# Loading x in ten pieces and computing a turn's PSUM addresses together, in a graph layer on one core

**Trace summary.** One profiled execution on the slowest core, in us unless ns is written; L12 is line 12 of the kernel. 1 busy time (PEld: TensorE's weight loads), 2 busy tenths in 40 slices (PEclk: granted clock), 3 DMA queues, 4 the chain that ended last, 5 costly groups with the idle time before them and its releaser, 6 DMA issues.

```text
span 814.7 us, 32068 instructions
## 1 busy us (share of the span) xinstructions
PE 740.5 (91%) x11366; PEld 712.2 (87%) x11367; DVE 719.1 (88%) x2349; ACT 490.0 (60%) x998; POOL 413.1 (51%) x410
## 2 busy tenths in 40 slices
PE   4798999999999999999999887989898987899995
PEld 3597988899999999999999787989898986888895
DVE  8899999999999999999996398989898988788885
ACT  1254666666666666666567653555555552788776
POOL 3065667777777777777777102000000001788883
PEclk9999999999999999999999999999999999999999
DMA  6365685566665666655664877999999980012112
GB/s 210 111 212 172 204 191 196 191 200 200 215 229 204 208 203 225 217 200 206 214 214 149 274 230 225 281 284 282 287 281 284 280 273 1 27 51 64 52 64 64
DMA packets 75740, 156.30 MB, mean 192 GB/s; under 512 B 11563, under 2 KB 51756, under 8 KB 75576
## 3 DMA queue, kind: packets, MB, share of 16 engines
q1 hardware_dynamic: 58808, 102.33, 41.7%
q0 software_dynamic: 16896, 53.54, 18.2%
HBM read 95.47 MB, written 60.37 MB: 191 GB/s over the span
## 4 chain that ended last, share of the span: by engine, by line
PE 47%; DVE 37%; issue 7%; ACT 4%; POOL 3%; DMA 2%; SPq 1%; DVEq 0%; ACTq 0%; POOLq 0%
PE ps L831 27%; DVE onehot L1199 18%; PE ps L767 9%; DVE perm L1104 6%; PE ps L893 5%; DVE pre L1238 2%; DVE attr_buf L1019 2%; DVE attr_buf L1013 2%; POOL h_low L613 2%; DMA out<-z 2%; ACT h_high L711 1%; DVE stats L1263 1%; DVE z L1258 1%; PE ps L758 1%; PE ps L784 1%
## 5 line engine op out<-in xcount | busy, mean ns | idle before, releaser
L585 POOL DMA_INDIRECT sorted_rows<-payload,idx x264 | 300.5, 1138 | 143.2 <-ACT payload L634 63.3
L831 PE MATMUL ps<-attr_buf,perm 128*128 128x198 bf16 x3168 | 305.1, 254 | 1.1 <-ACT attr_buf L627 1.1
L634 ACT CAST payload<-ps 128x792 bf16<-128x792 f32 x264 | 213.3, 832 | 146.0 <-PE ps L831 141.5
L831 PEld LDWEIGHTS ps<-attr_buf,perm 128*128 128x128 bf16 x3168 | 290.8, 97 | 6.4 <-issue 1.4
L1104 DVE TENSOR_SCALAR perm<-place_of,pos 128x512 bf16<-128x512 int16 x792 | 245.7, 368 | 9.4 <-PE ps L831 6.9
L1199 DVE TENSOR_SCALAR onehot<-node_of,sup 128x256 bf16<-128x256 int16 x903 | 197.5, 291 | 41.6 <-PE ps L893 23.7
L893 PE MATMUL ps<-sup,onehot 128*128 128x64 bf16 (+1 forms) x6192 | 196.2, 193 | 26.9 <-DVE onehot L1199 24.7
L893 PEld LDWEIGHTS ps<-sup,onehot 128*128 128x128 bf16 x6192 | 193.6, 98 | 29.7 <-issue 29.7
L692 ACT ACTIVATE apart<-node_of,sup 128x256 bf16<-128x256 int16 x129 | 65.6, 509 | 98.2 <-PE ps L893 98.1
L604 POOL TENSOR_TENSOR xs<-xs,b_all 125x256 f32<-125x256 f32 x50 | 37.4, 769 | 171.0 <-DMA xs<-in_x 171.0
L767 PE MATMUL ps<-xt,w1x 128*128 128x125 f32 x800 | 99.8, 279 | 0.7 <-ACT xt L639 0.7
(11 more groups left out here) (147 smaller groups left out, 596.3 us busy)
## 6 DMA issues: line engine op xcount, KB each, us to landing
sup<-sorted_rows SPq DMA_DIRECT2D x129, 396.0 KB, 4.0
attr_buf<-in_edge_attr SPq DMA_DIRECT2D x43, 576.0 KB
out<-z SPq DMA_DIRECT2D x25, 224.0 KB
xs<-in_x SPq DMA_DIRECT2D x12, 448.0 KB
x_stage<-in_x SPq DMA_DIRECT2D x47, 112.0 KB
sorted_rows<-payload,idx POOLq DMA_INDIRECT x264
pre<-jump_d SPq DMA_DIRECT2D x1, 1560.0 KB, 10.3
pre<-first_d SPq DMA_DIRECT2D x1, 780.0 KB, 7.1
```

Of the source, the lines that this page charges most:

```text
L585: pool.indirect_dma_start(out=sorted_rows, out_offset=bass.IndirectOffsetOnAxis(ap=idx[:, n:n + 1], axis=0), in_=payload[s][:, :], in_offs ...
L634: nc.scalar.copy(payload[s][:, :].rearrange("p (r w) -> p r w", w=PART), slots_p[s % PSUM_BUFS]).then_inc(s_pay, 1)
L831: last = nc.tensor.matmul(slot_p[s % PSUM_BUFS][r].rearrange("p (h f) -> p h f", f=PLANE), places, parts(a, t * CB + s), start=(t == 0 and ...
```

**Old kernel.**

| what | us |
|---|---|
| median of 3 runs | 819.31 (816.51 to 819.87) |
| the profiled execution | 816.51 |
| its span | 814.7 |
| TensorE matmul busy | 740.5 (91%) |
| VectorE busy | 719.1 (88%) |
| ScalarE busy | 490.0 (60%) |
| GpSimd busy | 413.1 (51%) |
| DMA engines' mean busy share, 580 to 600 and 600 to 620 us | 0.90 and 0.95 |

**Computes.**

```python
sums = segment_sum(edge_attr, src, num_segments=6250)
counts = segment_sum(ones(100000), src, num_segments=6250)
agg = sums / maximum(counts, 1.0)[:, None]
combined = concatenate([x, agg, u[zeros(6250)]], axis=1)
h = relu(combined @ W1 + b1)
out = layernorm(x + h @ W2 + b2, axis=-1)      # no scale or shift, eps 1e-5
```

**Modification.** There are two parts. TensorE's `super_turn` takes all table addresses of a turn ahead of the turn's first matmul, where it took each one just ahead of its own matmuls. SyncE loads x in ten pieces of five columns in turns 1 to 10 (before: twelve of four columns in turns 3 to 14 and one of two columns in turn 15), counts them on five semaphores instead of one, loads the last stage's weights after turn 0 instead of turn 2, and reads the row addresses of turn 0 after it has waited for the sorted rows, not ahead of that.

```diff
-X_TURN = 3
-X_COLS = 4
-X_PIECES = COLS // X_COLS
-X_PIECE = X_COLS * DIM
+X_PIECES = 10
+X_PIECE = COLS * DIM // X_PIECES
+X_PARTS = 5
+X_PART = X_PIECES // X_PARTS
...
-        s_xs = sem("s_xs")
+        s_xs = [sem(f"s_xs{k}") for k in range(X_PARTS)]
...
             sp.wait_ge(s_where_in, 16)
+            sp.wait_ge(s_zero_super, 2 * 16)
+            for s in range(CB):
+                sp.wait_ge(s_sent[s], 16 * CHUNKS)
+
...
-            find_rows(0)
-            sp.wait_ge(s_zero_super, 2 * 16)
-            for s in range(CB):
-                sp.wait_ge(s_sent[s], 16 * CHUNKS)
-
-            super_turn(0, found=True)
-            for m in range(1, X_TURN):
-                super_turn(m)
+            super_turn(0)
             sp.wait_ge(s_pre, COLS + 1)
...
-            with sp.Fori(X_TURN, X_TURN + X_PIECES) as m:
+            for k in range(X_PARTS):
+                with sp.Fori(1 + k * X_PART, 1 + (k + 1) * X_PART) as m:
+                    super_turn(m)
+                    for lo, hi in ((0, XPART), (XPART, NP)):
+                        sp.dma_start(xs[lo:hi, bass.ds(m * X_PIECE - X_PIECE, X_PIECE)],
+                                     x_v[lo:hi, bass.ds(m * X_PIECE - X_PIECE, X_PIECE)]).then_inc(s_xs[k], 16)
+            with sp.Fori(X_PIECES + 1, SUP_TURNS) as m:
                 super_turn(m)
-                for lo, hi in ((0, XPART), (XPART, NP)):
-                    sp.dma_start(xs[lo:hi, bass.ds(m * X_PIECE - X_TURN * X_PIECE, X_PIECE)],
-                                 x_v[lo:hi, bass.ds(m * X_PIECE - X_TURN * X_PIECE, X_PIECE)]).then_inc(s_xs, 16)
-            super_turn(X_TURN + X_PIECES)
-            for lo, hi in ((0, XPART), (XPART, NP)):
-                sp.dma_start(xs[lo:hi, X_PIECES * X_PIECE:COLS * DIM], x_v[lo:hi, X_PIECES * X_PIECE:COLS * DIM]
-                             ).then_inc(s_xs, 16)
             super_turn(SUP_TURNS, SUPER_PAIRS - SUP_TURNS * PAIR_BUFS)
...
-            pool.wait_ge(s_xs, 2 * 16 * (X_PIECES + 1))
+            for k in range(X_PARTS):
+                pool.wait_ge(s_xs[k], 2 * 16 * X_PART)
...
             def super_turn(m, count=BODY):
                 pe.load(table_regs[0:count], where_row[0:1, bass.ds(m * BODY, count)])
+                at = [pe.snap(table_regs[k], min_val=0, max_val=(PAIR_BANKS - 1) * 1024 + (BANK_COLS - 1) * ROW)
+                      for k in range(count)]
                 for k in range(count):
-                    at = pe.snap(table_regs[k], min_val=0, max_val=(PAIR_BANKS - 1) * 1024 + (BANK_COLS - 1) * ROW)
                     pe.wait_ge(s_hot_d, m * BODY + (k + 1))
...
-                                last = nc.tensor.matmul(ps[:, bass.ds(at + h * 512, width)],
+                                last = nc.tensor.matmul(ps[:, bass.ds(at[k] + h * 512, width)],
```

More of the change, by code:

```diff
@@ L106 @@
 assert LOOKS % TURN == 2
-X_TURN = 3
-X_COLS = 4
-X_PIECES = COLS // X_COLS
-X_PIECE = X_COLS * DIM
+X_PIECES = 10
+X_PIECE = COLS * DIM // X_PIECES
+X_PARTS = 5
+X_PART = X_PIECES // X_PARTS
 B2_AHEAD = 3
-assert X_TURN + X_PIECES + 1 == SUP_TURNS
+assert X_PIECES < SUP_TURNS
 STEPS = COLS // 2
@@ L480, in _, with super_turn @@
             sp.wait_ge(s_where_in, 16)
+            sp.wait_ge(s_zero_super, 2 * 16)
+            for s in range(CB):
+                sp.wait_ge(s_sent[s], 16 * CHUNKS)
             row_regs = [sp.alloc_register(f"row_reg{k}") for k in range(PAIR_BUFS)]
-            def find_rows(m, count=PAIR_BUFS):
+            def super_turn(m, count=PAIR_BUFS):
                 sp.load(row_regs[0:count], where_row[0:1, bass.ds(m * PAIR_BUFS + SUPER_COLS * P, count)])
-            def super_turn(m, count=PAIR_BUFS, found=False):
-                if not found:
-                    find_rows(m, count)
                 for k in range(count):
```

**Effect.** The edit cost 0.54% of the run time.

The changed kernel takes 822.88 us (median of 10 runs, 821.01 to 827.47); the kernel before takes 819.27 us beside it (10 runs). The ratio is 1.0054, 95% interval 1.0035 to 1.0073, so the change costs 4.4 us (2.9 to 6.0).

The account below looks back on a forecast made before the run. TensorE's own queue at each turn's head was taken as the bound: 0.62 us a turn over 16 full turns makes 9.8 us, the rest small. It forecast 828.0 us, range 818 to 832, without spelling out the sum.

Parts of the forecast that it names:

- A longer head is paid in full: Head of each table-stage turn: four one-hots are ready by then, so TensorE and VectorE both pay any added head time.
- In-stream address operations are hidden by the queue: Between the table stage's matmuls: TensorE's queue runs ahead and hides address operations there, 41 ns each.
- The strongest rival: Table-stage matmuls: TensorE's queue paces them at 31 ns, each removed operation returns 41 ns; then 819 us; no separate chance given.
- 15 x 41 ns = 0.62 us a turn: Head of each table-stage turn: 15 of 16 address operations move ahead of the first matmul; 16 full turns make 9.8 us.
- I see nothing that gives it back: Table stage: nothing offsets the added 9.8 us, as the turns already pay 31.5 us of "issue" idle.
- The rest of the loads' new order: Table-stage x loads: larger pieces, two turns earlier, called small; landings stay hidden with DMA engines 0.90 to 0.95 busy.
- The b2 additions merely move: GpSimd's first additions of b2 move into the middle of the table stage; GpSimd has time to spare.
- SyncE's later register load is covered by TensorE's longer head: SyncE's first register load comes behind the waits, about 1 us later; TensorE's longer head covers most of that.

**Why the direction was right and the size twice too large.**

**Main cause.** The change made the kernel 4.4 us slower (ratio 1.0054, interval 1.0035 to 1.0073), because taking the 16 PSUM addresses of a turn together puts them behind the register load and ahead of the first matmul, where TensorE and VectorE both stand still. With that part alone the kernel took 825.45 us against 819.93, 6.4 us more by the ratio (4.7 to 8.0; the medians differ by 5.5); idle time ahead of a turn rose from 1.27 to 1.60 us in each of 16 turns. The other part of the change gave 2.4 us back.

- **A longer head is paid in full: right.** The prediction held that four ready one-hots can't bridge it. With eight addresses at the head a turn took 13.40 us, with sixteen 13.61 us, against 13.27 us before.
- **In-stream address operations are hidden by the queue: right.** The strongest rival was that TensorE's queue sets the pace, so that 41 ns come back for each operation taken out of the stream. The 384 matmuls of a turn took 12.00 us with the 16 operations among them and 12.00 us without, so nothing came back; 32 others of the matmuls' own stayed among them in both.
- **15 x 41 ns = 0.62 us a turn: wrong in size, and this is the step that failed.** It took 41 ns, the price of one operation standing alone, for each of 15. The trace after has two fused operations a turn for all 16 addresses, 148 and 180 ns in one turn, so 0.29 us more than one of 41 ns. A turn grew by 0.33 to 0.35 us, and the addresses alone cost 5.6 us by the turns' lengths, where the prediction had 9.8. The 828.0 us forecast lie 1.1 us under that sum (819.3 + 9.8 = 829.1), by no term that the prediction names, and its range, 818 to 832, began below the time before, so that falling into it says little. It gave "slower by over 0.5%" a chance of 0.68; the 0.54% measured lie on that line, with an interval on both sides of it.
- **"I see nothing that gives it back": wrong.** The reason given, 31.5 us of idle time that the turns already pay, doesn't bear on it, and only about 21 us of it (15 x 1.37) lie at the heads of turns; the rest lies in stalls of turns 0 and 2 and at the stage's end. Loading the last stage's weights after turn 0 instead of turn 2 was counted as nothing. Alone it makes the kernel 2.3 us faster (1.1 to 3.4). Before, GpSimd's work on the weights fell into turn 2, and one VectorE operation beside it lasted 3.66 us instead of 0.28; TensorE idled for 3.61 us, its granted clock fell to 0.50, and the turn took 18.57 instead of 13.27 us. Moved to turn 0, the work costs 3.9 us there and saves 5.3. The rest of the loads' new order was rightly called small: with all of it the kernel took 817.73 us, with the weights alone 817.52.
- **The b2 additions merely move: right.** They lengthened turn 15 by about 2 us before and lengthen turn 10 by 1.8 us now. With the loads' new order alone, turns 10 and 11 paid 3.2 us in the profiled execution, where the granted clock fell to 0.69 behind the additions.
- **SyncE's later register load is covered by TensorE's longer head: it costs nothing, but not for that reason.** From the start of the matmuls that clear the tables to the stage's first matmul it took 1.92 us before and 2.26 us after, and 2.27 us with the addresses alone, where SyncE's load was not moved. With the load moved and TensorE's head as short as before it took 1.91 us, so there was nothing to cover.

The sum by what was measured is 5.6 - 2.3 = 3.3 us from the turns' lengths and the weights, or 6.4 - 2.4 = 4.0 us from the two parts' times, against 4.4 measured (3.6 by the medians).

Why the stall in turn 0 grows from 0.18 us to 2.65 to 2.97 us when the weights are loaded there stays open. A late fetch of instructions is the likeliest cause (the traces show a packet of an instruction queue 2.2 to 2.9 us ahead of the end of each such stall), but no run delayed or advanced that packet by itself.

**What to carry to other kernels.**

Where an engine starts a loop turn with a register load, count what its queue does between that load and the first real instruction: it was paid in every turn here, while the same operations between matmuls cost nothing (12.00 us with and without them). Don't price a batch of register operations by the duration of a single one; after a regrouping they may be fused. Where another engine's block of work collides with the pacing engines, where it falls can be worth nearly half as much as a change in the loop itself (2.3 us against 5.6). Look at what its loads do at the new place too: here they made a stall of 0.18 us one of 2.96 us, and 3.9 of the 5.3 us gained were lost again.

**What the hardware did that was not expected.**

- Eight address operations taken together show as one fused operation with a median of 173 ns, and sixteen as two of 148 and 180 ns, so 20 to 22 ns an address; one alone shows 41 ns.
- One VectorE operation that has a median of 281 ns took 3.656 us while GpSimd subtracted twice in float32 (1.26 and 2.33 us), and the granted clock of TensorE fell to 0.50 (1.2 GHz) behind the idle time that followed. Beside GpSimd's float32 additions of about 0.72 us each the longest one took 0.77 to 0.82 us: it lasted about as long as GpSimd's work beside it.
- TensorE's queue stood still in its first pass through the loop in the middle of a block, ahead of the 153rd matmul in every kernel and ahead of the 273rd in all but one, with no semaphore there, and not in later passes. The second stall was 0.18 and 0.19 us in two kernels that load the weights in turn 2, was missing in the third, and was 2.65 to 2.97 us in each of the three that load them in turn 0.
- The DMA view shows a 16 KB packet of an instruction queue ahead of each of these stalls' ends. With the weights' loads alone moved, one begins between 472.50 and 472.75 us and TensorE goes on at 474.98; before, one begins between 468.25 and 468.50 us and TensorE goes on at 471.04. The two windows, with packets, MB and share:

```profile
q8 instruction: 1, 0.02, 27.8%
q8 instruction: 1, 0.02, 35.1%
```

From the packet to the next matmul it is 2.2 to 2.9 us in all of them. Where the weights are loaded in turn 0, the second packet comes about 7 us behind the first, in place of 4, and the DMA engines' share is 1.07 from 466 to 472 us, in place of 0.76 before. A third packet some microseconds later is followed by no such stall. The Trainium skill says in "Runtime: NRT & Kernel Launch", section "Instruction fetch mechanics", that a sequencer fetches its instructions in blocks by a DMA queue of its own; the packets agree with that, but the view doesn't say whose queue it is, and no run here separates the fetch from the loads.
